# Dropping repeated waits on VectorE, stating every wait at TensorE's products, and issuing up by 128 columns

**Profile.** One profiled execution on the slowest core, in us unless ns is written; L12 is line 12 of the kernel. 1 busy time (PEld: TensorE's weight loads), 2 busy tenths in 40 slices (PEclk: granted clock), 3 DMA queues, 4 the chain that ended last, 5 costly groups with the idle time before them and its releaser, 6 DMA issues.

```text
span 49.7 us, 1177 instructions
## 1 busy us (share of the span) xinstructions
PE 45.2 (91%) x394; PEld 38.4 (77%) x394; DVE 33.0 (66%) x87; ACT 22.3 (45%) x72; POOL 16.9 (34%) x35
## 2 busy tenths in 40 slices
PE   3999999989999999999999999999999999989500
PEld 4999997868799888865668888768899989759300
DVE  2248999898899799987633985482954460666700
ACT  0910284956799999000404003384592011546400
POOL 5229279922839805303998000000003300040000
PEclk9999999999999999999999999999999999999999
DMA  0396999920000000000000000000000000000191
GB/s 0 102 212 234 374 366 379 398 96 13 0 7 0 0 0 0 0 0 7 7 0 0 0 0 0 0 0 13 0 0 0 0 0 0 0 0 0 49 332 54
DMA packets 1910, 3.28 MB, mean 66 GB/s; under 512 B 224, under 2 KB 1120, under 8 KB 1904
## 3 DMA queue, kind: packets, MB, share of 16 engines
q1 hardware_dynamic: 1616, 2.99, 17.7%
q10 hardware_dynamic: 288, 0.22, 1.3%
HBM read 2.69 MB, written 0.52 MB: 65 GB/s over the span
## 4 chain that ended last, share of the span: by engine, by line
PE 71%; DVE 17%; issue 3%; ACT 2%; DVEq 1%; ACTq 0%
PE bank L723 9%; PE bank L731 9%; PE bank L724 8%; PE bank L736 8%; PE bank L784 5%; PE bank L744 4%; DVE hl L544 4%; PE bank L881 4%; PE bank L928 3%; PE bank L805 3%; PE bank L763 2%; PE bank L953 2%; PE bank L943 2%; PE bank L896 2%; PE bank L812 2%
## 5 line engine op out<-in xcount | busy, mean ns | idle before, releaser
L544 DVE SCALAR_TENSOR_TENSOR hl<-bank,hh 128x512 fp32r<-128x512 f32 x8 | 5.3, 687 | 2.2 <-ACT hh L350 2.2
L265 POOL TENSOR_TENSOR part<-e,rden 128x128 f32<-128x128 f32 (+1 forms) x2 | 0.7, 348 | 15.9 <-DVE rden L604 15.9
L327 ACT COPY wb<-wsub 128x128 f32 x26 | 5.8, 298 | 0.0
L350 ACT ACTIVATE hh<-bank 128x512 fp32r<-128x512 f32 x8 | 4.4, 594 | 3.0 <-PE bank L731 2.9
L736 PE MATMUL bank<-const-float32-0.0 128*128 128x128 f32 x16 | 4.0, 429 | 0.8 <-PEq L1110 0.8
L723 PE MATMUL bank<-hh,a2h 128*128 128x256 f32 (+1 forms) x12 | 4.2, 349 | 0.0
L736 PEld LDWEIGHTS bank<-const-float32-0.0 128*128 128x128 f32 x16 | 3.6, 330 | 0.7 <-issue 0.7
L723 PE MATMUL bank<-hh,woh 128*128 128x256 f32 (+1 forms) x12 | 4.1, 343 | 0.0
L332 ACT COPY y<-bank 128x256 f32<-128x256 f32 (+1 forms) x3 | 1.3, 445 | 5.8 <-PE bank L763 5.8
L731 PE MATMUL bank<-hl,woh 128*128 128x256 f32 (+1 forms) x12 | 3.8, 320 | 0.0
L724 PE MATMUL bank<-hh,a2l 128*128 128x256 f32 (+1 forms) x12 | 3.8, 320 | 0.0
(11 more groups left out here) (123 smaller groups left out, 121.5 us busy)
## 6 DMA issues: line engine op xcount, KB each, us to landing
wout<-w_out SPq DMA_DIRECT2D x1, 576.0 KB, 6.3
wsub<-w_subject SPq DMA_DIRECT2D x1, 512.0 KB, 4.0
win<-w_in SPq DMA_DIRECT2D x1, 320.0 KB, 4.5
bin_<-b_in SPq DMA_DIRECT2D x1, 256.0 KB, 5.1
late_sb<-late SPq DMA_DIRECT2D x1, 256.0 KB, 5.3
out<-res SPq DMA_DIRECT2D x1, 256.0 KB, 2.3
x_sb<-x_next SPq DMA_DIRECT2D x1, 192.0 KB, 3.9
pin<-pool_in SPq DMA_DIRECT2D x1, 146.0 KB, 6.2
```

The costliest lines, as they stand in the source:

```text
L327: act.copy(wb[:, b], wsub[:, bass.ds(at, D)]).then_inc(s["wb_ready"], 1)
L350: act.activation(hh[:, c, k], PS_HID[K * c + k][:], ACT.Relu).then_inc(s["hh_ready"], 1)
L544: dve.scalar_tensor_tensor(out=hl[:, c, k], in0=PS_HID[K * c + k][:], scalar=0.0, in1=f32(hh[:, c, k]), op0=ALU.max, op1=ALU.subtract).the ...
```

**Timings so far.**

| what | value |
|---|---|
| time, median of 3 runs | 51.72 us (51.52 to 51.73) |
| profiled execution, its own time | 51.53 us |
| its span in the profile | 49.7 us |
| granted TensorE clock | 1.000 |
| TensorE matmul busy | 45.2 us, 91%, 394 instructions |
| VectorE busy | 33.0 us, 66%, 87 instructions |
| ScalarE busy | 22.3 us, 45% |
| GpSimd busy | 16.9 us, 34% |
| chain that ended last | TensorE 71%, VectorE 17%, issue 3%, ScalarE 2% |

**Computes.**

```python
x = x + L0(x)   # zX * second difference along D + zY * the same along rows + zR * x * (1 - x)
x = x + L1(x)   # einsum('bnh,boh->bno', x, weight[subject]) + bias[subject]
x = x + L2(x)   # relu MLP 128 -> 512 -> 128, with a common and an expert low-rank term on both layers
x = x + L3(x)   # scores = tanh(x W1 + b1) v; masked softmax over rows; pooled rows / count
```

**Change tried.** VectorE loses waits on its own results where a later one of its results, or a wait nearby, already covers them; in part 0 `add_up` is issued ahead of `react_to`. On TensorE the waits for the split weights (b1h, b1l, a2h, a2l, woh, wol), which stood once in the main list, now stand in each function that reads them, ahead of its other waits. `up` is issued in pieces of 128 columns in steps 1 and 2 also, as it was in step 0 alone.

```diff
             def add_up(i):
-                dve.wait_ge(s["along_ready"], i + 1)
-                dve.wait_ge(s["across_ready"], i + 1)
+                dve.wait_ge(s["across_ready" if i < 2 else "along_ready"], i + 1)
...
             def add_x1(i):
-                dve.wait_ge(s["sums_ready"], i + 1)
                 dve.wait_ge(s["react_ready"], i + 1)
...
             def last_x1(h):
                 if not h:
                     dve.wait_ge(s["along_ready"], 3)
-                    dve.wait_ge(s["across_ready"], 3)
...
-                dve.wait_ge(s["sums_ready"], 3 + h)
                 dve.wait_ge(s["react_ready"], 3 + h)
...
             def split_x2(i):
-                dve.wait_ge(s["x2_ready"], i + 1)
-                dve.wait_ge(s["x2h_ready"], i + 1)
+                dve.wait_ge(s["x2_ready" if i < 2 else "x2h_ready"], i + 1)
...
             scale_second(0)
+            add_up(0)
             react_to(0)
-            add_up(0)
...
             split_x2(0)
-            dve.wait_ge(s["expert_ready"], 1)
             pick_low(0)
...
             def lora(i, *blocks):                # and whole_lora(k)
+                pe.wait_ge(s["b1h_ready"], 1)
+                pe.wait_ge(s["b1l_ready"], 1)
                 pe.wait_ge(s["lowh_ready"], i + 1)
...
             def to_mid(n, k):                    # and high_to_mid(k)
+                pe.wait_ge(s["a2h_ready"], 1)
+                pe.wait_ge(s["a2l_ready"], 1)
                 pe.wait_ge(s["hh_ready"], K * c + k + 1)
...
             def to_out(n, k):
+                pe.wait_ge(s["woh_ready"], 1)
+                pe.wait_ge(s["wol_ready"], 1)
                 pe.wait_ge(s["hh_ready"], K * c + k + 1)
...
             def up(n):
-                for gs in by_group(STEPS[n]["n"]) if n == 0 else [slice(0, P * STEPS[n]["n"])]:
+                for gs in by_group(STEPS[n]["n"]):
...
             low_products(1)
-            pe.wait_ge(s["b1h_ready"], 1)
-            pe.wait_ge(s["b1l_ready"], 1)
             pe.wait_ge(s["d_late"], 16)
             second_difference(2)
             for k in range(K):
                 whole_lora(k)
-            pe.wait_ge(s["a2h_ready"], 1)
-            pe.wait_ge(s["a2l_ready"], 1)
             high_to_mid(0)
             high_to_mid(1)
             low_to_mid(0)
-            pe.wait_ge(s["woh_ready"], 1)
-            pe.wait_ge(s["wol_ready"], 1)
             to_out(0, 0)
```

**Estimate beforehand.** TensorE and VectorE take turns setting the pace, with VectorE on the chain from 16.5 to 23.9 us. Three removed waits give 3 x 0.06 = 0.18 us, so 51.72 - 0.18 = 51.54 us, range 51.20 to 51.95.

**Outcome.** Faster: a run takes 0.77% less time than it did.

The changed kernel takes 51.29 us (median of 17 runs), the kernel before 51.70 us in the same comparison. The ratio is 0.9923, with a 95% interval of 0.9898 to 0.9947, so the change saves about 0.40 us (0.27 to 0.53). The profiled execution took 51.03 us, with a span of 49.2 us.

A forecast was written before the change was run, and what follows sets the result against it.

The forecast's parts named there:

- The two waits before the halves of the last x1: VectorE, third batch: removing two separate waits on its own results saves 0.06 us each on the path.
- The forecast's path through VectorE: Third batch, 16.5 to 23.9 us: VectorE makes x1 and hl, and TensorE's next product waits for hl.
- The forecast's price for a wait: VectorE's separate wait on its own just-written result: 0.02 us plus 0.04 us of issue.
- The wait before x1 in the second batch: VectorE: removing it saves 0.06 us, as TensorE awaits this x1 in an idle gap of 0.18 us before 10.94.
- TensorE's new waits: Nearly sixty, all long satisfied: hidden at 512 columns; 0.00 to 0.03 us per 256-column group, most likely near zero.
- The road to 52.5 us: TensorE's 256-column products: unhidden waits delay sixteen weight loads by 0.06 us each, 0.96 us; slower by over 0.5%: 0.20.
- up by 128 columns: Splitting up on TensorE moves the same columns, so no gain or loss was counted.

**Why the prediction was right in time and direction, and wrong in one of its steps.**

It forecast 51.54 us, a gain of 0.18 us, and the kernel took 51.29 us, 0.40 us less than before (0.27 to 0.53). That is 0.77% (0.53 to 1.02), so faster by over 0.5%, which the prediction gave a chance of 0.40, the same as to a change within 0.5%, where its own 0.18 us lay. That the time fell into the range of 51.20 to 51.95 us is in part luck: of the 0.28 us that the traces account for, 0.21 us come from a cause that the forecast did not have.

**The main cause.** The largest part of the gain that the traces show, 0.21 of 0.28 us, comes from a stall of 0.46 us that the change moved by accident. Before the change VectorE stood still for 0.46 us in front of the last half of x1, the 62nd instruction of its list, and TensorE's product on the next hl (the low part of a block of the hidden layer) started 0.2 us later than TensorE could have. The change takes ten instructions out ahead of this place. The 62nd instruction is now the second of a small pair for the counts, near 27 us, and that pair took 0.36 us before and after. With all waits kept and one useless instruction added near the start, the stretch of TensorE up to that product fell from 2.02 to 1.81 us, as in the changed kernel. With the same x1 put back at the 62nd place of the changed kernel behind a wait of its own, the stall came back, TensorE's stretch was 1.97 us, and that kernel's ratio to the one before was 1.0001 (0.9965 to 1.0037). With the same wait and two places earlier, the stall was gone and the stretch 1.81 us again.

**The two waits before the halves of the last x1, counted with 0.06 us each: wrong.** This is the step that failed. The waits do cost VectorE some 0.07 us each (react to x1 takes 0.52 us with them and 0.45 us without), but TensorE has its own work in those 2 us, and without the stall it is not VectorE that it waits for: the chain that ended last then stays on TensorE. With both waits kept and the stall away, TensorE's stretch was the same 1.81 us as without them, so in the changed kernel, where the stall is away, they are worth 0.00 us and not 0.12 us. Only with the stall left in place does such a wait count: with the first of the two removed and the stall put back, the stretch was some 0.05 us shorter than before. The forecast's path through VectorE thus held only as long as the stall did. The forecast had no term for the stall, and 0.21 us belonged to it where the sum had 0.12 us for waits. The chain that ended last had shown the stall before the change, as 0.46 us of "issue" right behind the second of these waits:

```profile
22.23 0.02 DVEq L488
22.25 0.46 issue
22.71 0.42 DVE x L489
```

The forecast's price for a wait was read at the first half of x1, where the same place holds the usual 0.04 us.

**The wait before x1 in the second batch, the second 256 tokens, 0.06 us: right, with 0.07 us measured.** VectorE went from react to x1 in 10.41 - 9.89 = 0.52 us before and in 10.33 - 9.88 = 0.45 us after, and TensorE's stretch up to the products that wait for x1 fell from 0.91 to 0.84 us. It stayed at 0.91 us in the two kernels that kept VectorE's waits (one with a useless instruction more, one with the change's TensorE lines alone), and was 0.84 us in all three that dropped them.

**TensorE's new waits, near zero: right.** The 256-column products follow each other every 0.12 us with the two extra waits, as without them, and with the change's TensorE lines alone the ratio was 1.0011 (0.9975 to 1.0047). The road to 52.5 us, sixteen groups each delayed by 0.06 us, did not open.

**up by 128 columns, nothing: right.** In the chain that ended last the 256 columns of step 1 took 0.43 us in two instructions before and 0.44 us in four after; step 2 took 0.45 and 0.46 us.

The traces account for 0.07 + 0.21 = 0.28 us. The median's 0.40 us is larger, with 0.27 us as the lower end of its interval. In the profiles VectorE's last operation starts 46.63 - 46.31 = 0.32 us earlier; the 0.04 us between are the balance of small pieces, most of them between 20 and 22 us. What lies behind that operation, up to the end of the span, took 3.1 us before and 2.9 us after, but also 2.9 us with the change's TensorE lines alone, so those 0.2 us are not put down to the change. Whether the rest of the 0.40 us is more than the spread of executions stays open.

**What to carry to other kernels.**

An entry of "issue" ten times as long as its neighbours of the same kind (here 0.46 against 0.04 us), on an engine that waits for nothing, may belong to a place in the engine's list and not to the work there. Before a small gain or loss is put down to the instructions that were removed, add one useless instruction early where the engine idles: if the stall moves, the time was the place's. And a wait's price counts only where the engine that needs the result has nothing else to do, so take the stretch of the engine that sets the end, not that of the one that waits.

**What the hardware showed that was not expected.**

The stall of 0.46 us, which went with the 62nd place of VectorE's list, looks like code being loaded, though the traces do not prove that. The table of queues has 3 instruction packets of together 0.02 MB on one queue, before and after, and in the view by windows (busy time of each engine, granted clock, DMA share, GB/s) some 16 GB/s over 0.5 us, or 8 KB, go by soon behind the 62nd instruction. In the three kernels with the stall (the one before, the one with the change's TensorE lines alone and the one with x1 put back at the 62nd place) this packet starts 0.66 to 0.68 us after that instruction does. It is not the only one near: another of 8 KB follows 1.1 to 1.4 us later in them, and the traces do not name the engine that a packet is for. The kernel before, where the 62nd instruction started at 22.71 us, and then the changed kernel, where it is the second of the pair that starts at 27.26 us:

```profile
22.70:23.20 0.50, 0.50 (x4) 0.11 (x3) 0.49 (x4) 0.00 (x0) 0.00 (x0) 1.00 0.00 0
23.20:23.70 0.50, 0.50 (x17) 0.36 (x16) 0.50 (x3) 0.00 (x0) 0.49 (x1) 1.00 0.06 16
```

```profile
27.20:27.70 0.50, 0.50 (x3) 0.38 (x3) 0.47 (x4) 0.00 (x0) 0.00 (x0) 1.00 0.00 0
27.70:28.20 0.50, 0.50 (x4) 0.41 (x3) 0.47 (x3) 0.00 (x0) 0.00 (x0) 1.00 0.06 16
```

The Trainium skill, page "Runtime: NRT & Kernel Launch", section "Instruction fetch mechanics", says that each engine streams its instructions in blocks and that crossing into the next one is "mostly hidden". If the 62nd place is such a crossing, the trace agrees where the instruction has VectorE's earlier work to hide behind: with one instruction more the 62nd is a wait, and x1 behind it stood 0.52 us after react, the usual time. It does not agree where the place lies right behind a wait on VectorE's own last result: there 0.46 us showed, in three kernels of six, the same to 0.02 us.
